# Decoder attention on one core: reordered maxima, bias tables built inside the causal stage, V products over 128 rows

## The edit

- In a step, TensorE turns the row maxima behind the new scores, no longer ahead of them; VectorE reduces the new scores ahead of the cast of the turned maxima.
- The sums are stored ahead of the numerators, each with a semaphore of its own, and the load of the sums waits for the sums alone.
- `relative_bias` is gone: the line is made ahead of the steps, stored at step 20, its 30 windows are loaded two in a step from step 22, and the tables are cast in steps 50 to 67 of the causal stage.
- The V products of the cross stages contract over 128 rows instead of 77; the rows of V from 77 on are set to zero by a scaled copy, once for each of three buffers.

```diff
                 for s in range(last + 1):
...
-                        sp.dma_start(num_dram[q % 2].rearrange("j i n -> i j n"), raw[0:P:4, q % 2]).then_inc(raw_stored[q % 2], 16)
                         sp.dma_start(den_dram[q % 2].rearrange("(j g) n -> g j n", g=4), raw[1:P:32, q % 2]
-                                     ).then_inc(raw_stored[q % 2], 16)
+                                     ).then_inc(den_stored[q % 2], 16)
+                        sp.dma_start(num_dram[q % 2].rearrange("j i n -> i j n"), raw[0:P:4, q % 2]).then_inc(num_stored[q % 2], 16)
...
-                        sp.wait_ge(raw_stored[q % 2], 2 * nth(q))
+                        sp.wait_ge(den_stored[q % 2], nth(q))
...
+                        sp.wait_ge(num_stored[q % 2], nth(q))
...
+                    if rel and s == 20:
+                        sp.wait_ge(line_copied, 1)
+                        sp.dma_start(lines, line[:]).then_inc(line_stored, 16)
+                    if rel and s >= 22:
+                        if s == 22:
+                            sp.wait_ge(line_stored, 16)
+                        for tile, src, landed in (w for w in (next(to_load, None), next(to_load, None)) if w):
+                            sp.dma_start(tile, src).then_inc(landed, 16)
...
+                    if rel and s == 50:
+                        act.wait_ge(windows_in, 96)
+                        nc.scalar.activation(rel.w["bias"][:].rearrange("p (u j) n -> p u j n", j=2),
+                                             wide[:].rearrange("p u j g n -> p u j (g n)"), ACT.Copy).then_inc(bias_done, 1)
...
+                        if of(q).cross and nth_cross(q) <= 3:
+
+                            old = v_ones[64:P, q % 3].rearrange("p b h v -> p (b h v)")
+                            nc.scalar.activation(old, old, ACT.Copy, scale=of(q).w["live"][64:P, 0:1]).then_inc(cut_done, 1)
+                            act.wait_ge(cut_done, nth_cross(q))
...
+                if rel:
+                    for v in range(4):
+                        rows = slice(32 * v, 32 * v + 32)
+                        nc.vector.tensor_copy(rel.w["turn64"][rows, :], c.turn[rows, P - 32 - 32 * v:P - 32 * v]).then_inc(turn64_done, 1)
+                    dve.wait_ge(line_made, 2)
+                    nc.vector.tensor_copy(line[:], ps_a[0:H, 0:2 * span].rearrange("p (w n) -> p w n", w=2)).then_inc(line_copied, 1)
+
                 for s in range(last + 1):
-                    n = s - S_AT - 1
-                    if 0 <= n < PAIRS and n % 2 == 1:
-                        b = n // 2
-
-                        dve.wait_ge(turn_made, b + 1)
-                        if b >= 2:
-                            dve.wait_ge(st_made, 2 * (b - 1))
-                        nc.vector.tensor_copy(max_rows[:, b % 2, :], ring[:, (2 * s - 1) % 3, 0, 0:P]).then_inc(turn_done, 1)
-
                     n = s - S_AT
                     if 0 <= n < PAIRS:
...
                         nc.vector.tensor_reduce(row_max[:, b % 2, 2 * half:2 * half + 2, 0:4],
                                                 ring[:, (2 * s + 1) % 3, :, 0:4 * nk].rearrange("p j (g k) -> p j g k", g=4),
                                                 AX.X, ALU.max).then_inc(max_done, 1)
+
+                    n = s - S_AT - 1
+                    if 0 <= n < PAIRS and n % 2 == 1:
...
+                        nc.vector.tensor_copy(max_rows[:, b % 2, :], ring[:, (2 * s - 1) % 3, 0, 0:P]).then_inc(turn_done, 1)
...
+                    if rel and 50 <= s < 68:
+                        k = s - 50
+                        half, u = divmod(k % 6, 3)
+                        full, out = wideT[:, half, u].rearrange("p g n -> p (g n)"), rel.w["biasT"][:, half, u, :]
+                        if k < 6:
...
+                            nc.vector.tensor_copy(out, full).then_inc(biasT_high, 1)
+                        else:
+                            low = slice(32, 64) if k < 12 else slice(96, P)
...
+                            nc.vector.tensor_tensor(out[low], full[low], out[low], ALU.subtract).then_inc(biasT_low, 1)
...
+                if rel:
+                    for way in range(2):
+                        mm(ps_a[0:H, way * span:(way + 1) * span], rel.w["rel_bias"][:], rel.w["buckets"][:, way * span:(way + 1) * span],
+                           start=True, stop=True).then_inc(line_made, 1)
...
-                    if 1 <= n <= PAIRS and n % 2 == 0:
-
-                        pe.wait_ge(max_done, n)
-                        if n >= 4:
-                            pe.wait_ge(turn_done, n // 2 - 1)
-                        mm(ring[:, (2 * s - 1) % 3, 0, 0:P], row_max[:, (n // 2 - 1) % 2].rearrange("p j g -> p (j g)"),
-                           c.minus_identb[:], start=True, stop=True).then_inc(turn_made, 1)
                     if st_on:
                         ring_free(2 * s)
...
                         next(one, None)
                         next(two, None)
 
+                    n = s - S_AT
+                    if 1 <= n <= PAIRS and n % 2 == 0:
+
+                        pe.wait_ge(max_done, n)
+                        if n >= 4:
+                            pe.wait_ge(turn_done, n // 2 - 1)
+                        mm(ring[:, (2 * s - 1) % 3, 0, 0:P], row_max[:, (n // 2 - 1) % 2].rearrange("p j g -> p (j g)"),
+                           c.minus_identb[:], start=True, stop=True).then_inc(turn_made, 1)
+
...
-                                ins = mm(ps_o[32 * g:32 * g + VW, j * P:(j + 1) * P], v_ones[0:nk, q % 3, r, 4 * j + g, :],
-                                         probs[0:nk, n % 4, (4 * jj + g) * P:(4 * jj + g + 1) * P], start=True, stop=True)
+                                ins = mm(ps_o[32 * g:32 * g + VW, j * P:(j + 1) * P], v_ones[:, q % 3, r, 4 * j + g, :],
+                                         probs[:, n % 4, (4 * jj + g) * P:(4 * jj + g + 1) * P], start=True, stop=True)
...
-                for st in stages:
-                    if st.rel:
-                        relative_bias(nc, Names(nc, stage), c, st.w, st.name, lines)
```

More of the change, by code:

```diff
@@ L70, in blk, with attention @@
     return ap[:, bass.ds(b, 1), :].rearrange("p b n -> p (b n)")
-def attention(nc, c, stages, ahead, *, x_dram, ctx_dram, scratch):
+def attention(nc, c, stages, ahead, *, x_dram, ctx_dram, scratch, lines):
     ALL = len(stages) * NG
@@ L153, in attention @@
         masked = sb("masked", [P, 2, P], BF16) if causal_any else None
+        rel = next((st for st in stages if st.rel), None)
+        if rel:
+            span = P + S_CTX - 1
+            rel.w["bias"] = sb("bias", [P, 4, 4 * S_CTX], BF16)
+            rel.w["biasT"] = sb("biasT", [P, 2, 3, 4 * P], F16)
+            rel.w["turn64"] = sb("turn64", [P, 32], F16)
+            line = sb("line", [H, 2, span], F32)
+            wide = sb("wide", [P, 2, 2, 4, S_CTX], F32)
+            wideT = sb("wideT", [P, 2, 3, 4, P], F32)
+        line_made, line_copied, line_stored = sem("line_made"), sem("line_copied"), sem("line_stored")
+        windows_in, windowsT_in = sem("windows_in"), sem("windowsT_in")
+        bias_done, biasT_high, biasT_low, turn64_done = (sem(x) for x in ("bias_done", "biasT_high", "biasT_low", "turn64_done"))
         ring = a.ps(f"{name}_ps_ring", [P, 3, 2, 512])
@@ L179, in attention @@
         cleared = sem("cleared")
+        cut_done = sem("cut_done")
         masked_done = sem("masked_done")
@@ L184, in attention @@
         pv_made, raw_done = sem("pv_made"), sem("raw_done")
-        raw_stored = pair_of_sems("raw_stored")
+        den_stored, num_stored = pair_of_sems("den_stored"), pair_of_sems("num_stored")
         sums_in = pair_of_sems("sums_in")
@@ L214, in _, with windows @@
                         sp.dma_start(c.x[:, rows, :], x_dram[:, rows, :]).then_inc(x_in[n], 16)
+                def windows():
+                    window = lambda u, odd, first, n: bass.AP(lines.tensor, (2 * u + odd) * 4 * 2 * span + first,
+                                                              [[1, n], [2 * span, 4], [1, S_CTX]])
+                    for u in range(2):
+                        yield wide[:, u, 0], window(u, 0, 0, P), windows_in
+                        yield wide[64:P, u, 1], window(u, 1, 0, 64), windows_in
+                        yield wide[0:64, u, 1], window(u, 1, 64, 64), windows_in
+                    windowT = lambda half, jj, u: bass.AP(
+                        lines.tensor, (2 * half + jj) * 4 * 2 * span + span + 32 * (2 - u) - (96 - S_CTX), [[1, 32], [2 * span, 4], [1, P]])
+                    for jj in range(2):
+                        for part in range(2):
+                            rows = slice(64 * jj + 32 * part, 64 * jj + 32 * part + 32)
+                            for half in range(2):
+                                for u in range(3):
+                                    yield wideT[rows, half, u], windowT(half, jj, u), windowsT_in
+                to_load = windows() if rel else iter(())
                 def load_ctx(q):
@@ L386, in _ @@
```

(37 more changed lines are left out.)

## The program it belongs to

```python
x = x + attn0(layernorm(x)); x = x + xattn0(layernorm(x), ctx); x = x + ffn0(layernorm(x))
x = x + attn1(layernorm(x)); x = x + xattn1(layernorm(x), ctx); x = x + ffn1(layernorm(x))
# xattn1
bias = transpose(rel_bias[buckets(mem - ctx)])          # 16 heads x 128 x 77
scores = einsum('bhtd,bhsd->bhts', q, k) + bias
attn = einsum('bhts,bhsd->bhtd', softmax(scores), v)
```

## Where the time went without the edit

| | |
|---|---|
| time, median of 3 runs | 2288.22 us (2284.24 to 2310.7) |
| the profiled execution's own time, its span | 2294.69 us, 2292.9 us |
| busy: PE, DVE, ACT, POOL | 1776.5, 1340.9, 1165.5, 1167.5 us |
| 60 to 340 us (A0): PE busy, granted clock | 241.83 us, 0.98 |
| 340 to 640 us (A1): PE busy, granted clock | 269.29 us, 0.78 |
| 1380 to 1700 us (A2): PE busy, granted clock | 290.09 us, 0.95 |
| 1700 to 2010 us (A3): PE busy, granted clock | 288.30 us, 0.99 |

### One profiled run, no edit

How to read it: one execution, slowest core, us unless ns; L and a number is a source line. 1 busy time by engine, 2 the same in 40 slices (tenths; PEclk the granted TensorE clock), 3 DMA queues, 4 the chain that set the end, 5 groups by cost and what they waited for, 6 DMA issues and landing times. The chain is left out here.

```text
span 2292.9 us, 71573 instructions
## 1 busy us (share of the span) xinstructions
PE 1776.5 (77%) x29614; PEld 1176.7 (51%) x29614; DVE 1340.9 (58%) x2806; ACT 1165.5 (51%) x1640; POOL 1167.5 (51%) x1049
## 2 busy tenths in 40 slices
PE   4888889999967937877777418999989999994544
PEld 2555556666656834544554204555555555553533
DVE  2777764555466776866655235777765444433762
ACT  2777775767623424544444104666766666641132
POOL 3455543444233617888888715777775333301124
PEclk9999995889757968989888756999999999975567
DMA  5444443444321112433343342333333333324222
GB/s 167 135 148 134 145 139 109 128 126 131 100 84 23 55 46 67 81 69 69 69 74 50 34 113 79 116 125 126 119 124 113 115 118 112 119 77 133 55 60 46
DMA packets 224975, 225.61 MB, mean 98 GB/s; under 512 B 61808, under 2 KB 171168, under 8 KB 224672
## 3 DMA queue, kind: packets, MB, share of 16 engines
q1 hardware_dynamic: 199328, 201.62, 29.2%
q0 software_dynamic: 25344, 19.62, 6.5%
HBM read 143.12 MB, written 78.42 MB: 97 GB/s over the span
## 5 line engine op out<-in xcount | busy, mean ns | idle before, releaser
L477 DVE TENSOR_REDUCE A_row_max<-A_ps_ring 128x8 bf16<-128x1024 f32 (+1 forms) x512 | 516.6, 1009 | 327.8 <-PE A_ps_ring L563 324.7
L378 ACT ACTIVATE A_probs<-A_ps_ring 128x1024 f32<-128x1024 f32 (+1 forms) x512 | 524.9, 1025 | 310.3 <-PE A_ps_ring L642 305.9
L660 PE MATMUL A_ps_o<-A_probs,A_v_ones 128*32 128x128 f32 (+1 forms) x8192 | 357.2, 296 | 16.7 <-POOL A_probs L365 15.4
L660 PEld LDWEIGHTS A_ps_o<-A_probs,A_v_ones 128*32 128x32 f32 (+1 forms) x8192 | 206.4, 115 | 79.4 <-POOL A_probs L365 18.0
L1493 POOL DMA_INDIRECT M_experts_rows<-table,M_experts_index x144 | 170.6, 1184 | 147.8 <-DMA M_experts_index<-list 105.3
L1507 POOL DMA_INDIRECT acc<-M_experts_res,M_experts_index x128 | 214.9, 1679 | 43.9 <-issue 43.6
L578 PE MATMUL A_ps_ring<-A_q_parts,A_k_parts 32*128 32x128 f16 x4096 | 217.3, 227 | 0.0
L642 PE MATMUL A_ps_ring<-A_max_rows,sel 32*128 32x128 bf16 x4096 | 214.0, 225 | 0.2 <-issue 0.2
L563 PE MATMUL A_ps_ring<-A_k_parts,A_q_parts 32*128 32x128 f16 (+1 forms) x4096 | 192.9, 214 | 22.8 <-ACT A_probs L378 20.0
L563 PEld LDWEIGHTS A_ps_ring<-A_k_parts,A_q_parts 32*128 32x128 f16 x4096 | 114.3, 96 | 155.6 <-issue 135.8
L1577 ACT ACTIVATE M_experts_act_g<-M_experts_ps_g 128x512 f32<-128x512 f32 x128 | 75.8, 594 | 190.2 <-PE M_experts_ps_u L1755 188.7
(11 more groups left out here) (228 smaller groups left out, 3944.1 us busy)
## 6 DMA issues: line engine op xcount, KB each, us to landing
A_q_parts<-parts_q SPq DMA_DIRECT2D x128, 256.0 KB, 3.2
parts_q<-A_q_both SPq DMA_DIRECT2D x64, 256.0 KB, 2.1
A_k_parts<-parts_k SPq DMA_DIRECT2D x64, 256.0 KB, 3.2
numerators<-A_raw SPq DMA_DIRECT2D x64, 256.0 KB
A_outT<-numerators SPq DMA_DIRECT2D x64, 256.0 KB, 3.2
A_outT<-reciprocals SPq DMA_DIRECT2D x64, 256.0 KB, 3.3
A_k_parts<-parts_k SPq DMA_DIRECT2D x64, 154.0 KB, 2.9
parts_k<-A_k_both SPq DMA_DIRECT2D x32, 256.0 KB, 3.3
```

What stands on the lines that cost most here:

```text
L378: nc.scalar.activation(probs[0:nk, n % 4, :], ring[0:nk, (2 * s) % 3].rearrange("p j n -> p (j n)"), ACT.Exp, scale=scale).then_inc(exp_do ...
L477: nc.vector.tensor_reduce(row_max[:, b % 2, 2 * half:2 * half + 2, 0:4], ring[:, (2 * s + 1) % 3, :, 0:4 * nk].rearrange("p j (g k) -> p j ...
L660: ins = mm(ps_o[32 * g:32 * g + VW, j * P:(j + 1) * P], v_ones[0:nk, q % 3, r, 4 * j + g, :], probs[0:nk, n % 4, (4 * jj + g) * P:(4 * jj ...
```

## Timing with the edit

Slower: a run takes 0.61% more time than it did.

| | before | after |
|---|---|---|
| median of 20 runs | 2283.85 us (2265.32 to 2317.97) | 2295.4 us (2286.57 to 2302.4) |
| ratio | | 1.0061, 95% interval 1.0041 to 1.0081 |
| span of the profiled execution | 2292.9 us | 2297.0 us |
| its mean granted clock | 0.849 | 0.880 |

The account below looks back on a forecast made before the run. It took TensorE, working in program order, to be held up by the row maxima, and the bias build as the largest term. Gains and costs of 28 + 12 + 4 - 4 = 40 us gave 2248 us, range 2216 to 2268.

Parts of the forecast that it names:

- a gain of 12: Turned maxima behind the new scores: TensorE works during VectorE's reduction, gaining 10 us in the first stage, 2 in the causal.
- The strongest rival: Attention steps: reduction plus cast becomes the chain of every second step, 2331 us; slower by over 2% given 0.03.
- The bias block: Ahead of the second attention: the bias build moves under the causal stage except about 1.5 us, gaining 28 us.
- The scaled copies: ScalarE's copies of 2,048 elements per partition: about 2 us six times, of which 2 us remain as cost.
- the case that got a third: Cross stage: products over 128 rows keep the granted clock at 1.00, about 30 us more; chance a third.
- The sums stored first: Attention tails: storing the sums first shortens only the tails, gaining 2 us.

## Afterwards

### Why the prediction was wrong

It forecast 2248 us, a gain of 40 us. The kernel became 0.6% slower, and 2295.4 us lie outside the range of 2216 to 2268. (A0 and A1 are the self- and the cross-attention of the first layer, A2 the causal one and A3 the cross-attention with bias of the second.)

**Main cause: the new order of the turned maxima costs 50 us, where a gain of 12 was forecast.** (The turn is one matmul that turns the row maxima; a stage runs in steps, and it falls to every second one, the even.) With the order of before put back alone, on both engines, the kernel took 2246.02 us, 0.9761 of the kernel before (0.969 to 0.9832), where the whole change stands at 1.0061. Eight steps went from 17.60, 17.17, 21.10 and 21.45 us back to 17.01, 16.17, 20.60 and 20.39 us in the four stages; 16 times the difference is 50 us, and the two spans differ by 52.3 us. The step that failed reads: "With the new scores ahead of the turned maxima, TensorE has work while the reduction runs." The 26.8 us that TensorE waited for the row maxima in the first stage were taken for time to be won. But the scores that were put there wait for something of their own, the exponential that frees their place in the ring of three places in PSUM, and this ends at nearly the same time: waits of 30.1 us became 31.5 us in the same stretch, mostly with the exponentials named in place of the maxima. Meanwhile the turn itself was moved out of the idle end of the odd step (0.29 to 0.58 us in the mean of each stage before) into the even step, which always holds projections and has no idle time (0.01 us at most in the mean of each stage before). In A3 such an even step grew from 2.75 to 3.02 us.

Two parts of the 50 us can be told apart. With the turn put behind the subtraction instead of ahead of it, the kernel took 2269.4 us, and the steady steps gave back 22 us: so much was lost because the turn delayed the subtraction, and the exponentials behind it, by 0.26 us. The other 28 us stay as long as the turn is in the even step, wherever it stands there: in A3 the mean even step took 2.70 us with the old order, 2.86 with the turn behind the subtraction and 2.96 as changed, and TensorE was idle in none of them.

**The strongest rival, the prediction's way to slower, had the right sign and the wrong mechanism.** It put the kernel at 2331 us, with the cast behind the reduction on VectorE as the new chain of every second step. With VectorE's order alone put back, all four stages kept their steps to 0.01 us; the time fell to 0.9991 of before, in other places than the steady steps.

**The bias block: the size of the gain was right, its price was not.** For building the bias tables among the causal stage's steps, instead of in a block ahead of it, 28 us were forecast. From the start of the experts' last scatter to the causal stage's first exponential it took 89.2 us before and 61.1 after, 28.1 less (89.0 with the block put back); the experts ahead took 3.8 us longer, so the whole stretch shrank by 24.3 us. The prediction priced the moved subtractions at "2 us" and the moved casts of the tables at nothing. Steps 24 to 48 of the causal stage took 72.9 us, and 63.4 with the block put back: the moved work cost 9.5 us. VectorE did not have the room: with the block put back, its busy time over these steps was 45.82 us of 63, with the moved work 66.59 of 73, and TensorE waited for its cast of the maxima (6.8 us in six waits). Casts and subtractions had taken 1.76 and 6.73 us of VectorE in the block, and took 5.3 and 13.1 us among the steps. A subtraction took 0.68 us alone, and 1.60 us where GpSimd's addition of 1.27 us began just before it. The Trainium skill, "SBUF — State Buffer", section "SBUF: two separate sides", says that the two engines share a pair of ports that one instruction holds to its end, among others when VectorE reads two tensors from SBUF and GpSimd reads SBUF as well. The trace agrees: that subtraction ends at 1471.50, 0.54 us behind GpSimd's end at 1470.96, about as if it had begun there, and so it is each time: seven of the twelve subtractions began within a GpSimd instruction, and all seven ended 0.54 or 0.55 us behind its end.

**The scaled copies: "about 2 us of ScalarE six times" was right, "of which I estimate 2 us remain" was not.** They zero the added rows of V. Each took 2.0 us. Without them, and with the 128 rows kept, the kernel took 2269.36 us, 0.9896 of before, against 1.0061 with them. 19 us of it lie in the steps around the two changes of stage. A copy stands ahead of an exponential that TensorE is waiting for. At the change to A1 each of the three was followed by a wait of 3.0 us and 3.4 to 6.8 us at the lower clock, so that 11.5 us were lost for three times 2.0; without the copies the clock did not fall there. At the change to A3, where 7.3 us were lost, the clock fell once without the copies too. ScalarE's share of busy time, 51%, says nothing of room at such a place.

**The clock: the case that got a third came true.** The prediction had it that products over 128 rows may keep the clock at 1.00 in the cross stage, worth about 30 us. With 77 rows A1 ran at 0.805 (before) and 0.830 (the change with 77 rows put back), and with 128 rows at 0.963 to 1.000 in all six other profiles. Between 77 and 128 rows, both without the copies, A1 took 303.8 and 269.1 us. (In the second the added rows hold old values and not zeros; with zeros and the copies it took 277.5 us.) So this part was worth 35 us, near the 30 that the prediction gave it, and the copies that zero the added rows took much of it.

**The sums stored first:** "2 us" from the tails; each of the two became 1.3 us shorter. No run puts the stores alone back, so the cause is not shown.

Put together for the two profiled executions: 24 us won at the block, 3 in the tails, 35 by the clock of A1 and some 10 in A0, where single groups of eight steps stood above the median before (three of them, 8 us, at falls of the clock; no run isolates why after has none in mid-stage); 48 lost by the order, some 10 in the causal stage's slots and 19 by the copies. That makes 5 us lost; the spans differ by 4.1 us. The nearness is in part luck: the slower start of A3, 28.3 us for eight steps instead of 22.1, and falls of the clock at its end are not in the sum.

### What to carry to other kernels

A wait of an engine that works in program order is a place as well as a loss: before work is moved into it, look for what the next instruction waits for, and before work is moved out of it, look whether its new place has idle time. Read slack step by step and not from a mean: the odd steps were idle and the even ones full here. An operation that runs only six times can cost more than its own length if it stands ahead of the operation that the busiest engine waits for.

### What the runs showed of the hardware

- What one 128x128 matmul between groups of smaller ones costs depends on its neighbours. Eight matmuls over 32 rows are followed by the next kind 0.32 us after their start (1836.17 to 1836.49); the single turn delays the subtraction by 0.26 us between two groups over 32 rows, and the V products by 0.16 us between the subtraction and them. The Trainium skill, "TensorEngine Tiling (Array Packing)", section "Key Properties", says that a change of the tiling mode drains the engine. The trace agrees as far as it goes: the place with two changes more costs 0.10 us more than the place with one more.
- The rows that a matmul contracts over bore on the granted clock. The V products are as many in either case, and 77 rows took 279 ns in A3 where 128 rows took 281 in A2, yet A1's clock was 0.805 and 0.830 with 77 rows, and 0.963 or more with 128. With 77 rows it also fell in mid-stage (47.8 us at the lower level from 462 us in one of the two profiles), where the six with 128 have no fall between 370 and 570 us. In A3, which has the bias matmuls besides, the clock was 0.949 and 0.947 with 77 rows and 0.947 to 0.985 with 128, and in all eight profiles it fell only in the stage's first and last 40 us: there the rows made no difference.
- With 128 rows the times also spread less: 2286.57 to 2302.4 us over 20 runs of the changed kernel, against 2265.32 to 2317.97 over as many of the kernel before, and 2295.16 to 2357.09 over ten with 77 rows put back, where the mean clock went from 0.867 to 0.836 between the shortest and the longest.
